# Spread x0 tile in PSUM for the pair products, and the sum of a tile ended on GpSimd

### What is the reference?

```python
z = jnp.einsum('bfd,bgd->bfgd', x0, xk).reshape(b, f * g, d)   # b 512, f 39, d 16
cur = jnp.einsum('bpd,pm->bmd', z, W)                          # m 128; three layers, xk = cur
...
result = jnp.sum(jnp.concatenate(outs, axis=1), axis=-1)
h = jnp.concatenate([result, dense_ctx], axis=1)
h = jnp.maximum(h @ W_top1 + b_top1, 0.0)
h = jnp.maximum(h @ W_top2 + b_top2, 0.0)
y = h @ W_top3
```

### What was edited?

The pair products read `SPREAD`, a PSUM copy of `spread` that ScalarE makes (`keep_spread`), from chunk 1 on; the transposed x0 moves to a part of the MISC bank. ScalarE now owns groups 0, 2, 4 and 6. VectorE holds four chains in place of two, and each begins by adding to ScalarE's products of group 0. GpSimd adds ScalarE's other three groups and VectorE's four chains and folds the sum to x2 itself; the two merges on VectorE are gone. The gathers of tiles 0 to 2 stand behind the tile's tree in place of behind its first add. The places of pair products, weighings and x0 copies shift by some groups. Declarations and the first chunk's start are cut here.

```diff
-OWNER = "DADADADADD"
+OWNER = "ADADADADDD"
...
-FIRST_LOADS = 3
+FIRST_LOADS = 2
 MID_LOADS = 2
-REST_LOADS = ZT + 1 - FIRST_LOADS - MID_LOADS
-PAIRS_AT = {(0, 0): 0, (0, 4): 1, (0, 6): 2, (0, 9): 3, (1, 4): 4, (1, 6): 5, (1, 9): 6}
-WEIGH_AT = {(0, 6): 0, (0, 9): 1, (1, 2): 2, (1, 5): 3, (1, 9): 4, (2, 2): 5, (2, 5): 6}
-MERGE_AT = 0, 4
-PAIRS_FIRST = {(1, 4): 0, (1, 6): 1, (1, 8): 2, (1, 9): 3, (2, 2): 4, (2, 4): 5, (2, 6): 6}
-WEIGH_FIRST = {(1, 8): 0, (1, 9): 1, (2, 0): 2, (2, 2): 3, (2, 4): 4, (2, 6): 5, (2, 9): 6}
-REST_AT = {(0, 4): [0, 1], (0, 6): [2, 3, 4, 5, 6]}
+REST_LOADS = ZT - FIRST_LOADS - MID_LOADS
+PAIRS_AT = {(0, 3): 0, (0, 5): 1, (0, 8): 2, (1, 1): 3, (1, 5): 4, (1, 7): 5, (1, 9): 6}
+WEIGH_AT = {(0, 7): 0, (0, 9): 1, (1, 2): 2, (1, 5): 3, (1, 9): 4, (2, 2): 5, (2, 5): 6}
+KEEP_SPREAD_AT = 0, 0
+PAIRS_FIRST = {(1, 5): 0, (1, 7): 1, (1, 8): 2, (1, 9): 3, (2, 3): 4, (2, 5): 5, (2, 7): 6}
+WEIGH_FIRST = {(1, 8): 0, (1, 9): 1, (2, 0): 2, (2, 2): 3, (2, 5): 4, (2, 7): 5, (2, 9): 6}
+KEEP_SPREAD_FIRST = 1, 1
+REST_AT = {(0, 5): [0, 1], (0, 7): [2, 3, 4, 5, 6]}
 TURN_REST_AT = (0, 7)
 WEIGH_REST_AT = {(0, 8): [0, 1], (0, 9): [2, 3, 4, 5, 6]}
 G_AT = 9
-TURN_AT = (2, 1)
+TURN_AT = (3, 3)
+KEEP_XT_AT = (3, 2)
...
+        x0_tail = sb("x0_tail", [128, F])
...
-        accd = sb("accd", [128, 2, 2, M])
+        accd = sb("accd", [128, 2, FG, M])
...
-        XTB = ps("XTB")
-        XT = XTB[:, 0:TPC * F].rearrange("p (k f) -> p k f", k=TPC)
+        SPREAD = ps("SPREAD")
+        XT = MISC[:, FP * TB:FP * TB + TPC * F].rearrange("p (k f) -> p k f", k=TPC)
...
-                             ).then_inc(first_in, 16)
+                             ).then_inc(spread_in, 16)
                 for z in range(ZT):
                     sp.dma_start(rot[0:ZROWS[z], z, lo:CHUNK],
                                  bass.AP(tensor=scratch_t, offset=SPT * z * CHUNK + lo,
                                          ap=[[CHUNK, RP], [CHUNK, SPT], [1, CHUNK - lo]])
-                                 ).then_inc(first_in if z < FIRST_LOADS - 1 else
-                                            mid_in if z < FIRST_LOADS - 1 + MID_LOADS else rest_in, 16)
+                                 ).then_inc(first_in if z < FIRST_LOADS else
+                                            mid_in if z < FIRST_LOADS + MID_LOADS else rest_in, 16)
...
-                    pool.wait_ge(prod_ready, t * AG + 2)
-                    nc.gpsimd.tensor_tensor(sum4[:, :], prod[:, par, 0, :], prod[:, par, 1, :],
+                    pool.wait_ge(prod_ready, t * AG + 3)
+                    nc.gpsimd.tensor_tensor(sum4[:, :], prod[:, par, 1, :], prod[:, par, 2, :],
                                             ALU.add).then_inc(pool_step, 1)
-                    if k < TPC - 1 and gathers[0] and not (first and k == 0):
-                        for i in GATHERS_AT[k]:
-                            gather(i, rows_now, emb, emb_in)
-                    for a in range(2, AG):
-                        n = A_WIDTH[a]
-                        pool.wait_ge(prod_ready, t * AG + a + 1)
-                        pool.wait_ge(pool_step, t * POOL_STEPS + a - 1)
-                        nc.gpsimd.tensor_tensor(sum4[:, 0:n], sum4[:, 0:n], prod[:, par, a, 0:n],
-                                                ALU.add).then_inc(pool_step, 1)
-                    pool.wait_ge(pool_step, t * POOL_STEPS + AG - 1)
+                    pool.wait_ge(prod_ready, t * AG + 4)
+                    pool.wait_ge(pool_step, t * POOL_STEPS + 1)
+                    nc.gpsimd.tensor_tensor(sum4[:, :], sum4[:, :], prod[:, par, 3, :],
+                                            ALU.add).then_inc(pool_step, 1)
+                    pool.wait_ge(acc_step, t * DF + DF)
+                    pool.wait_ge(pool_step, t * POOL_STEPS + 2)
+                    nc.gpsimd.tensor_tensor(sum4[:, :], sum4[:, :], accd[:, par, :, :].rearrange("p a m -> p (a m)"),
+                                            ALU.add).then_inc(pool_step, 1)
+                    pool.wait_ge(pool_step, t * POOL_STEPS + 3)
+                    if not (first and k == 0):
+                        pool.wait_ge(x2_ready, t)
                     nc.gpsimd.tensor_tensor(sum2[:, :], sum4[:, 0:2 * M], sum4[:, 2 * M:4 * M],
                                             ALU.add).then_inc(pool_step, 1)
                     if k == TPC - 1 and gathers[1]:
...
                         pool.wait_ge(head_done, 1)
                         set_rows(2, rows_now, first=True)
                         pool.wait_ge(rows_set, 3)
-                    pool.wait_ge(pool_step, t * POOL_STEPS + AG)
+                    pool.wait_ge(pool_step, t * POOL_STEPS + 4)
                     if not fresh:
-                        pool.wait_ge(x2_ready, t - 1)
-                    nc.gpsimd.tensor_tensor(sum1[:, par, :], sum2[:, 0:M], sum2[:, M:2 * M],
-                                            ALU.add).then_inc(pool_step, 1)
+                        pool.wait_ge(g_done, t - 1)
+                    nc.gpsimd.tensor_tensor(x2[:, par, :], sum2[:, 0:M], sum2[:, M:2 * M],
+                                            ALU.add).then_inc(x2_ready, 1)
                     if k == TPC - 1 and gathers[1]:
                         for i in GATHERS_AT[k]:
                             gather(i, rows_now, emb, emb_in)
                     if first and k == 0:
                         for i in range(0, GATHERS_AT[0].stop):
+                            gather(i, rows_now, emb, emb_in)
+                    if k < TPC - 1 and gathers[0] and not (first and k == 0):
+                        for i in GATHERS_AT[k]:
                             gather(i, rows_now, emb, emb_in)
...
-            def keep_xt(c, part):
-                tiles = slice(0, TPC - 1) if part == 0 else slice(TPC - 1, TPC)
+            def keep_xt(c):
                 act.wait_ge(xt_done, c + 1)
-                nc.scalar.copy(x0t[:, tiles, :], XT[:, tiles, :]).then_inc(xt_ready, 1)
-            def fill_diag(half):
+                nc.scalar.copy(x0t[:, 0:TPC - 1, :], XT[:, 0:TPC - 1, :]).then_inc(xt_ready, 1)
+                nc.scalar.copy(x0_tail[:, :], XT[:, TPC - 1, :]).then_inc(xt_kept, 1)
+            def keep_tail(c):
+                act.wait_ge(xt_kept, c)
+                nc.scalar.copy(x0t[:, TPC - 1, :], x0_tail[:, :]).then_inc(xt_ready, 1)
+            def fill_diag(c, half):
+                act.wait_ge(xt_ready, c * 2 + 2)
                 for b in range(half * TB // 2, (half + 1) * TB // 2):
                     rows = slice(b * D // 32 * 32, b * D // 32 * 32 + 32)
-                    done = nc.scalar.activation(diag[rows, :, b, 0:F], XT[rows, :, :], ACT.Copy,
+                    done = nc.scalar.activation(diag[rows, :, b, 0:F], x0t[rows, :, :], ACT.Copy,
                                                 scale=mask[rows, b:b + 1])
                 if half:
                     done.then_inc(diag_ready, 1)
+            def keep_spread(c):
+                act.wait_ge(spread_in, c * 16 + 16)
+                act.wait_ge(pairs_ready, c * ZT)
+                nc.scalar.copy(SPREAD[0:ZMAX, :], spread[:, :]).then_inc(spread_kept, 1)
...
-                                act.wait_ge(pool_step, summed(t - 2))
+                                act.wait_ge(acc_step, (t - 2) * DF + FG)
+                        if a == 1 and not (first and k < 2):
+                            act.wait_ge(pool_step, (t - 2) * POOL_STEPS + 2)
                         act.wait_ge(y_done, t * NG + g + 1)
                         for i, f in enumerate(GROUPS[g]):
                             done = nc.scalar.activation(
                                 prod[:, par, a, i * M:(i + 1) * M], Y[(k * NG + g) % NY][:, i * M:(i + 1) * M],
                                 ACT.Copy, scale=x0t[:, k, f:f + 1])
                         done.then_inc(prod_ready, 1)
-                        if a == 0 and k == 0 and not first:
+                        if (k, a) == (KEEP_SPREAD_FIRST if first else KEEP_SPREAD_AT) and not last:
+                            keep_spread(c + 1)
+                        if a == 1 and k == 0 and not first:
                             act.wait_ge(acc_step, t * DF)
                             act.wait_ge(prod_ready, t * AG)
-                            keep_xt(c, 1)
+                            keep_tail(c)
                         if a < 2 and k == 1 and not first:
-                            fill_diag(a)
+                            fill_diag(c, a)
                         if a == AG - 1 and k == 0 and first:
                             rest_of_chunk0()
-                        if a == 1 and k == TPC - 1 and not last:
+                        if (k, a) == KEEP_XT_AT and not last:
                             act.wait_ge(acc_step, t * DF)
                             act.wait_ge(prod_ready, t * AG)
-                            keep_xt(c + 1, 0)
+                            keep_xt(c + 1)
...
-                if z < FIRST_LOADS - 1:
```

(84 more changed lines are left out.)

### What did one profiled run look like?

The page is one execution under the profiler, slowest core; times in us unless marked ns, Lnnn a source line. Parts: engine busy times, 40 slices in busy tenths (PEclk is TensorE's granted clock), DMA queues, the critical chain, the costliest instruction groups (busy, mean ns, idle before and its releaser), DMA issues.

```text
span 692.9 us, 13337 instructions
## 1 busy us (share of the span) xinstructions
PE 657.2 (95%) x2571; PEld 467.4 (67%) x2571; DVE 634.3 (92%) x1819; ACT 427.1 (62%) x1345; POOL 550.5 (79%) x527
## 2 busy tenths in 40 slices
PE   6499999999999999999999999999999999999988
PEld 6366767676767676776767666767767676776663
DVE  3578999999999999999999989999999999997992
ACT  2444666666766766666667656666666666685761
POOL 6788888888889888888888788888888885566430
PEclk8789999999999999999999999999999999999999
DMA  6353404040221304040403113040404031200000
GB/s 215 105 158 134 133 4 135 2 122 16 77 61 30 107 12 126 3 135 2 135 3 106 31 28 110 12 126 2 135 2 134 3 97 38 79 1 0 1 0 0
DMA packets 31649, 45.37 MB, mean 65 GB/s; under 512 B 7081, under 2 KB 14748, under 8 KB 31378
## 3 DMA queue, kind: packets, MB, share of 16 engines
q1 hardware_dynamic: 26002, 43.90, 20.3%
q0 software_dynamic: 5632, 1.31, 2.4%
HBM read 42.65 MB, written 2.52 MB: 65 GB/s over the span
## 4 chain that ended last, share of the span: by engine, by line
PE 49%; DVE 18%; issue 12%; POOL 12%; ACT 3%; DMA 2%; DVEq 1%; SPq 1%; POOLq 0%; ACTq 0%
PE Y L784 12%; PE Y L786 11%; PE Y L785 11%; DVE accd L635 9%; PE X L732 7%; DVE pairs L583 6%; POOL emb L366 6%; POOL sum L387 4%; PE MISC L751 3%; DVE w1l L708 2%; ACT prod L492 1%; POOL sum L378 1%; PE Y L853 1%; DVE accd L630 1%; PE Y L900 1%
## 5 line engine op out<-in xcount | busy, mean ns | idle before, releaser
L635 DVE SCALAR_TENSOR_TENSOR accd<-Y,x0t,accd 128x128 f32<-128x128 f32 x1344 | 369.7, 338 | 8.8 <-PE Y L786 7.4
L492 ACT ACTIVATE prod<-Y,x0t 128x128 f32<-128x128 f32 x1024 | 291.7, 369 | 133.3 <-PE Y L786 129.7
L784 PE MATMUL Y<-w1h,x1h 128*128 128x512 f32 (+1 forms) x640 | 298.0, 466 | 14.4 <-DVE accd L635 13.0
L786 PE MATMUL Y<-w1h,x1l 128*128 128x512 f32 (+1 forms) x640 | 250.2, 391 | 0.0
L785 PE MATMUL Y<-w1l,x1h 128*128 128x512 f32 (+1 forms) x640 | 250.2, 391 | 0.0
L366 POOL DMA_INDIRECT emb<-in_tables,rows_now x165 | 187.4, 1136 | 47.5 <-issue 42.8
L387 POOL TENSOR_TENSOR sum<-sum,prod 128x512 f32<-128x512 f32 x128 | 174.2, 1361 | 15.1 <-ACT prod L492 7.3
L784 PEld LDWEIGHTS Y<-w1h,x1h 128*128 128x128 f32 x640 | 120.6, 189 | 80.9 <-DVE accd L635 34.7
L785 PEld LDWEIGHTS Y<-w1l,x1h 128*128 128x128 f32 x640 | 121.3, 190 | 40.6 <-issue 15.4
L786 PEld LDWEIGHTS Y<-w1h,x1l 128*128 128x128 f32 x640 | 120.7, 189 | 26.0
L583 DVE TENSOR_TENSOR pairs<-rot,spread 126x512 f32<-126x512 f32 (+1 forms) x112 | 121.9, 1090 | 9.7 <-PE X L732 5.4
(11 more groups left out here) (100 smaller groups left out, 316.8 us busy)
## 6 DMA issues: line engine op xcount, KB each, us to landing
rot<-x_scratch SPq DMA_DIRECT2D x105, 252.0 KB
spread<-x_scratch SPq DMA_DIRECT2D x15, 252.0 KB
emb<-in_tables,rows_now POOLq DMA_INDIRECT x165
w<-in_w SPq DMA_DIRECT2D x1, 2496.0 KB, 10.5
x_scratch<-emb SPq DMA_DIRECT2D x28, 53.6 KB
rot<-x_scratch SPq DMA_DIRECT2D x7, 189.0 KB
x0c<-x_scratch SPq DMA_DIRECT2D x15, 78.0 KB
G<-in_w SPq DMA_DIRECT2D x1, 1024.0 KB, 5.1
```

The lines of the kernel that those rows point to most:

```text
L492: done = nc.scalar.activation(prod[:, par, a, i * M:(i + 1) * M], Y[(k * NG + g) % NY][:, i * M:(i + 1) * M], ACT.Copy, scale=x0t[:, k, f: ...
L635: nc.vector.scalar_tensor_tensor(out=acc, in0=src, scalar=x0t[:, k, f:f + 1], in1=acc, op0=ALU.mult, op1=ALU.add).then_inc(acc_step, 1)
L784: nc.tensor.matmul(out_y, x1h[:, here], w1h[:, cols], start=True, stop=False)
L786: nc.tensor.matmul(out_y, x1l[:, here], w1h[:, cols], start=False, stop=True).then_inc(y_done, 1)
```

### How long did it take before?

| | |
|---|---|
| median of 3 runs | 696.19 us |
| profiled execution's own time | 694.89 us |
| its span | 692.9 us |
| TensorE (PE) busy | 657.2 us, 95% |
| VectorE (DVE) busy | 634.3 us, 92% |
| GpSimd (POOL) busy | 550.5 us, 79% |
| ScalarE (ACT) busy | 427.1 us, 62% |
| mean granted TensorE clock | 0.988 of full speed |
| GpSimd: add of two 128x512 tiles (L387), 128x256 (L390), 128x128 (L403) | 1.361, 0.746, 0.463 us each |
| GpSimd: one gather (L366) | 1.136 us |
| one chunk: from a 2.30 us pair product at 310.93 us to the one at 348.68 us | 37.75 us |

### What was expected?

TensorE (37.75 us a chunk), VectorE and GpSimd were taken to share the bound; with late gathers the hand-over makes a chunk about 40.5 us, 2.7 more, over 14 chunks +38 us: 732 us, range 697 to 745.

### What happened to the run time?

New time over old: 1.1147, so slower.

The changed kernel took 776.73 us (median of 4 runs, 772.28 to 776.99) against 696.08 us for the kernel before in the same session: a ratio of 1.1147, 95% interval 1.1104 to 1.119. It is 80.7 us slower. The profiled execution took 776.99 us, with a span of 775.0 us.

What follows compares the result with a forecast made beforehand.

Steps and rivals of the forecast that it cites:

- the chain that does it: Tile 2's gathers, store and spread load come after x2; spread lands at T+15.5 and ScalarE stands still some 6 us.
- VectorE gets room, by cheaper pair products and without the merges: Every tile: the 0.79 us merge and its smaller partner leave VectorE; pair products fall from 1.12 us towards 0.68.
- the prediction's other case: Hand-over: loads land in time, TensorE and GpSimd set about 36.3 us a chunk, kernel near 676 us; chance of faster 0.24.
- The gathers come behind x2, the loads land late, ScalarE, VectorE and then TensorE stand still: Chunk hand-over: gathers end T+8.7, spread lands T+15.5; ScalarE stands some 6 us, VectorE waits, five Y banks absorb only part.
- From the end of ScalarE's copy, 24.3 us to the next tile 2's end: Rest of the chunk after the copy's end at T+16.2: 24.3 us counted to the next tile 2's end.
- A chunk of 40.5 us, 16.2 to the end of the copy and 24.3 from there: Steady chunks: about 40.5 us each, so 2.7 us more, over 14 chunks +38 us.
- The upper bound of 745 us: Whole kernel: top of the predicted range of 697 to 745 us around 732 us.

### Why the direction was right and the size was not

The prediction said slower, 732 us in a range of 697 to 745, and named the chain that does it; the kernel took 776.7 us. The main cause of the measured outcome is the place of the gathers of tiles 0 to 2, which moved from behind the first add of GpSimd's sum to behind its last; the three of tile 2 are the last that the store of the next chunk's rows waits for. With these gathers alone put back, and all else of the change kept, the kernel took 671.8 us in place of 776.7; with these gathers alone moved in the kernel before, that one took 781.3 us in place of 695.6. The late gathers cost twice in every chunk: 5.7 us of waiting for the loads, and 1.85 us because TensorE works at half its clock behind the wait.

- *VectorE gets room, by cheaper pair products and without the merges.* Right. A pair product takes 679 ns in place of 1120, and the merges are gone. With the gathers put back, the rest of the change is worth 23.8 us (671.8 against 695.6). A chunk then takes 36.34 us: the prediction's other case, in which the loads land in time, was forecast at 36.3 us a chunk and 676 us and was close.
- *The gathers come behind x2, the loads land late, ScalarE, VectorE and then TensorE stand still.* Right, step by step. Counted from T, the end of tile 2's matmuls at 369.9 us in one chunk, VectorE was forecast to end at T+1.8 (measured 371.8, T+1.9), x2 at T+5 (374.6, T+4.7), the gathers at T+8.7 (378.4, T+8.5), the store to start at T+10.5 (380.15, T+10.2), `spread` to have landed at T+15.5 (386.0, T+16.1).
- *From the end of ScalarE's copy, 24.3 us to the next tile 2's end.* This is the step that failed. It measured 26.4 us in one chunk (343.5 to 369.9) and 26.8 on average of 12, because TensorE runs at half its clock behind the wait, and no term of the prediction stands for that. In that chunk TensorE had stood still for 5 us and was granted 0.50 of its clock for the next 5.4 us (344.63 to about 350 us). With the gathers put back, where hardly a wait is left (0.6 us a chunk), the same way took 24.6 us on average, so the count was right for the full clock. With 19 matmuls that nothing needs put into the wait the clock stayed at 1.00, the same way measured 25.1 us (329.65 to 354.74, and on average), and the kernel took 751.5 us: 25 us of the 45 us by which the forecast fell short.
- *A chunk of 40.5 us, 16.2 to the end of the copy and 24.3 from there.* With the clock kept up by those matmuls a chunk still took 42.15 us, and 44.0 us without. The other 1.65 us are smaller mis-sizings of two terms: in both kernels the copy ended at T+17.0 on average in place of T+16.2, mostly since `spread` took 3.3 us from its load's issue to the copy's start (382.69 to 385.98) and not 2.5, and the way from there took 0.8 us more than forecast even at the full clock.
- *The upper bound of 745 us.* It lies 13 us above the forecast, and the cost behind the wait alone was 25. The steady part of the kernel before could not show that cost: from 100 to 600 us TensorE waited 0.6 us at most at a time, at a clock of 1.00. The start of the same trace does show it, and the prediction does not use it (the stretch, its length, the busy time of TensorE, its weight loads, VectorE, ScalarE and GpSimd, the granted clock, the DMA share and GB/s):

```profile
25.00:30.00 5.00, 0.05 (x1) 0.00 (x0) 1.10 (x3) 1.14 (x4) 3.78 (x5) 0.96 0.73 213
...
35.00:40.00 5.00, 5.00 (x11) 3.28 (x10) 3.01 (x2) 1.90 (x6) 4.60 (x5) 0.51 0.14 33
```

TensorE had next to no work from 25 to 30 us, and from 35 to 40 us it was busy throughout at half its clock.

The Trainium skill, "TensorE: Matmul & The Clock Gate", section "HAM oscillation — how this bites in real kernels", describes a loop in which a wait for DMA in each round brings TensorE to the next round at the lower clock, every time. This case's trace agrees: in eight more hand-overs of the changed kernel the granted clock was 0.54 to 0.84 on average over 6 to 10 us, and keeping TensorE busy in the wait raised its mean over the run from 0.934 to 0.984. That section would have pointed to the missing term ahead of time, though not to its size here.

### What carries over to other kernels?

Before moving an instruction that starts a transfer, follow the transfer to its consumer: here three gathers of 1 us each, 8 us later, made a load late for its first use and turned a 24 us gain into an 81 us loss. An engine with time to spare in total can still be the one that starts the next stage; give it the starting work first and the sum that nobody waits for yet second. When a forecast contains a wait of some us on TensorE, add a term for the granted clock behind it (here 1.85 us a chunk behind a wait of some 5 us), and look for the 0.50 in the trace after, and in any stretch of the trace before where TensorE stood still.

### What did the runs show of the hardware that was not expected?

- TensorE was granted half its clock not only in the wait but for some 5 us of work behind it (344.63 to about 350 us in the changed kernel, 397.11 to about 402 us without the PSUM copy). Work that is pulled ahead of such a wait need not be a gain: without the copy TensorE did one more group of matmuls before the wait, and the kernel took 789.4 us against 776.7. That the half clock behind the wait is the reason was not isolated.
- Pair products with one operand in PSUM took 674 to 689 ns each, whatever GpSimd did beside them; with both operands in SBUF the same product took up to 2323 ns in the kernel before (median 680). There all 27 products above 0.75 us (100 to 600 us) ran beside an add on GpSimd. The Trainium skill, "SBUF — State Buffer", section "Who interferes with whom", says that a VectorE instruction with two SBUF inputs contends with a GpSimd instruction that reads SBUF, and that one with at most one SBUF input, outside the 2-port perf modes, does not; the numbers of the pair products agree.
- The gathers on GpSimd paid too: 1132 ns on average in the kernel before, 999 with one operand in PSUM and the gathers put back to the same place. The move does as much by itself, since it takes them away from the products: with the gathers alone moved in the kernel before they took 999 ns as well.
- With `spread` read from SBUF again in the changed kernel, a product took 718 ns on average (120 to 560 us), little more than from PSUM. The two engines still met, but it was mostly GpSimd that paid: its adds of 128x512 that ran beside a product took 1.53 us on average, the others 1.29.
